# Cross-attention and FFN on one core: the split of the softmax into two half-precision planes dealt out anew between GpSimd, ScalarE and VectorE

### What is the reference?

```python
# x (4, 256, 256), ctx (4, 256, 128); 16 heads of 128
h  = layernorm(x)
q  = rmsnorm((h @ Wq).heads(16), gq)          # per head, over 128
k  = rmsnorm((ctx @ Wk).heads(16), gk)
v  = (ctx @ Wv).heads(16)
p  = softmax(q @ k.T / sqrt(128))             # 256 x 256 per head and batch
x  = x + (p @ v).merge() @ Wo
h  = layernorm(x)
h  = square(relu(h @ ternary(W_fc).T))        # 1024 wide
x  = x + rms_norm(h) @ ternary(W_proj).T
```

### Which lines change?

Before, head 0's values were normalised in place by GpSimd (`norm_p`), copied to the upper plane by ScalarE (`p_hi`) and subtracted by VectorE (`p_lo`); head 1's upper plane was written by GpSimd from the unnormalised values (`split_p_hi`), and VectorE made the factor 4096/sum (`rescale`) and the lower plane (`split_p_lo`). Now both heads go the second way, and GpSimd makes the factors, one tile each. `norm_p`, `p_hi` and `p_lo` are gone. The lists of all five engines are also put in new orders in the head and the tail; in the loop only the calls of this split change.

```diff
-        rs4 = sb("rs4", [P, QT])
+        rs4 = [sb(f"rs4{u}", [P, QT]) for u in range(2)]
 # GpSimd
-            def norm_p(n):
-                gp.wait_ge(rec_done[0], n + 1)
+            def split_p_hi(n, u):
+                gp.wait_ge(rec_done[u], n + 1)
+                wait_place(gp, n, u)
                 for t in range(QT):
-                    last = gp.tensor_scalar(Pr[0][:, t, :], Pr[0][:, t, :], rs[0][:, t:t + 1], UNIT,
+                    last = gp.tensor_scalar(planes(n, u, 0)[:, t], tiles_p(u)[:, t], rs[u][:, t:t + 1], UNIT,
                                             ALU.mult, ALU.mult)
-                last.then_inc(pn_done, 1)
+                last.then_inc(hi_done[u], 1)
+            def rescale(n, u):
+                gp.wait_ge(rec_done[u], n + 1)
+                if n >= 1:
+                    gp.wait_ge(lo_done[u], n)
+                gp.tensor_scalar(rs4[u][:, :], rs[u][:, :], UNIT, None, ALU.mult).then_inc(sc_done[u], 1)
...
             for i in range(HEAD, TAIL):
                 if i in W1_AT:
                     w1_home(W1_AT.index(i))
-                norm_p(i)
-                split_p_hi(i)
+                split_p_hi(i, 0)
+                rescale(i, 0)
+                split_p_hi(i, 1)
+                rescale(i, 1)
                 query_norms(i + 3)
...
 # ScalarE
-            def p_hi(n):
-                act.wait_ge(pn_done, n + 1)
-                wait_place(act, n, 0)
-                act.activation(planes(n, 0, 0), tiles_p(0), ACT.Copy).then_inc(hi_done[0], 1)
...
                 o_hi(i - 1, 0)
-                p_hi(i)
...
 # VectorE
             def recip(n, u):
                 dve.wait_ge(exp_done[u], n + 1)
                 if n >= 1:
-                    dve.wait_ge(hi_done[1] if u else pn_done, n)
+                    dve.wait_ge(hi_done[u], n)
+                    dve.wait_ge(sc_done[u], n)
                 dve.reciprocal(rs[u][:, :], su[u][:, :]).then_inc(rec_done[u], 1)
-            def p_lo(n):
-                dve.wait_ge(hi_done[0], n + 1)
-                dve.tensor_tensor(planes(n, 0, 1), tiles_p(0), planes(n, 0, 0), ALU.subtract).then_inc(lo_done[0], 1)
-            def rescale(n):
-                dve.wait_ge(rec_done[1], n + 1)
-                dve.tensor_scalar(rs4[:, :], rs[1][:, :], UNIT, None, ALU.mult).then_inc(sc_done, 1)
-            def split_p_lo(n):
-                dve.wait_ge(sc_done, n + 1)
-                dve.wait_ge(hi_done[1], n + 1)
+            def split_p_lo(n, u):
+                dve.wait_ge(sc_done[u], n + 1)
+                dve.wait_ge(hi_done[u], n + 1)
                 for t in range(QT):
-                    last = dve.scalar_tensor_tensor(planes(n, 1, 1)[:, t], tiles_p(1)[:, t], rs4[:, t:t + 1],
-                                                    planes(n, 1, 0)[:, t], ALU.mult, ALU.subtract)
-                last.then_inc(lo_done[1], 1)
+                    last = dve.scalar_tensor_tensor(planes(n, u, 1)[:, t], tiles_p(u)[:, t], rs4[u][:, t:t + 1],
+                                                    planes(n, u, 0)[:, t], ALU.mult, ALU.subtract)
+                last.then_inc(lo_done[u], 1)
...
                 maxes(i + 1, 0)
-                rescale(i)
...
                 o_lo(i - 1, 0)
-                p_lo(i)
+                split_p_lo(i, 0)
                 maxes(i + 1, 1)
-                split_p_lo(i)
+                split_p_lo(i, 1)
                 o_lo(i - 1, 1)
...
```

More of the change, by code:

```diff
@@ L466, in _ @@
             load_k(0)
+            load_q(0)
+            load_ctx(0)
             load_k(1)
-            load_ctx(0)
-            load_q(0)
+            load_wv(0)
             load_ctx(1)
-            load_wv(0)
+            load_q(1)
             load_k(2)
-            load_q(1)
+            load_wo(0)
+            load_q(2)
             load_wv(1)
-            load_q(2)
-            load_wo(0)
             load_q(3)
             load_k(3)
-            load_x(1)
+            load_wo(1)
             turn_q(0)
             load_q(4)
-            load_wo(1)
+            load_q(5)
+            load_x(1)
+            turn_q(1)
             load_k(5)
-            turn_q(1)
-            load_q(5)
             load_k(4)
+            load_q(6)
+            load_k(6)
             turn_q(2)
-            load_q(6)
             turn_p(0, 0)
             turn_p(0, 1)
-            load_k(6)
+            load_q(7)
             turn_q(3)
-            load_q(7)
             turn_p(1, 0)
-            turn_p(1, 1)
             load_ffn(0)
             load_k(7)
+            turn_p(1, 1)
             turn_q(4)
@@ L658, in _ @@
             ln_rstd(1, 0)
+            split_q_lo(0)
             split_k_hi(1)
-            split_q_lo(0)
-            split_k_hi(2)
+            gain_root()
             key_norms(0)
             split_k_lo(1)
-            gain_root()
+            split_k_hi(2)
             query_norms(0)
-            key_norms(1)
             split_q_hi(2)
             split_q_lo(2)
+            key_norms(1)
+            split_k_hi(3)
             split_q_hi(3)
-            split_k_hi(3)
             query_norms(1)
+            ctx_scaled(0)
+            key_norms(2)
             split_q_hi(4)
-            key_norms(2)
+            rescale(0, 0)
+            split_p_hi(0, 0)
             query_norms(2)
-            ctx_scaled(0)
-            norm_p(0)
-            split_p_hi(0)
+            rescale(0, 1)
+            split_p_hi(0, 1)
             split_q_hi(5)
-            query_norms(3)
             split_k_hi(4)
             key_norms(3)
+            split_k_hi(5)
+            split_q_hi(6)
+            query_norms(3)
             ctx_low(0)
[L683 to L686, removed]
+            split_k_hi(6)
             key_norms(4)
+            rescale(1, 0)
+            split_p_hi(1, 0)
+            ln_rstd(2, 1)
+            rescale(1, 1)
+            split_p_hi(1, 1)
             query_norms(4)
+            rescale(2, 0)
             split_q_hi(7)
-            split_k_hi(6)
-            norm_p(2)
-            split_p_hi(2)
+            split_p_hi(2, 0)
+            query_norms(5)
             key_norms(5)
[L694 to L697, removed]
+            split_p_hi(2, 1)
+            rescale(2, 1)
             split_k_hi(7)
+            split_p_hi(3, 0)
+            rescale(3, 0)
+            rescale(3, 1)
             query_norms(6)
+            split_p_hi(3, 1)
             key_norms(6)
@@ L715, in _ @@
                     ctx_scaled(CTX_AT[i + 1])
-            norm_p(27)
-            split_p_hi(27)
+            split_p_hi(27, 0)
+            rescale(27, 0)
+            rescale(27, 1)
             query_norms(30)
+            split_p_hi(27, 1)
             key_norms(30)
-            norm_p(28)
-            w2_home(0)
[L722 to L726, removed]
+            rescale(28, 0)
+            split_p_hi(28, 0)
+            query_norms(31)
+            key_norms(31)
+            split_p_hi(28, 1)
+            rescale(28, 1)
+            rescale(29, 0)
+            w2_home(0)
+            split_p_hi(29, 0)
             w2_home(1)
-            norm_p(30)
+            rescale(29, 1)
+            split_p_hi(29, 1)
+            split_p_hi(30, 0)
             w2_home(2)
-            w2_home(3)
-            split_p_hi(30)
-            norm_p(31)
+            rescale(30, 0)
+            rescale(30, 1)
+            split_p_hi(30, 1)
+            rescale(31, 0)
             gather(0)
+            split_p_hi(31, 0)
+            rescale(31, 1)
+            split_p_hi(31, 1)
             gather(1)
-            split_p_hi(31)
             gather(2)
             gather(3)
+            w2_home(3)
             gather(4)
@@ L904, in _ @@
             table()
+            ctx_hi(0, bS[0][:, 0:KT * P])
             split_q_hi(0)
-            ctx_hi(0, bS[0][:, 0:KT * P])
             x_hi(1)
             square_k(0)
+            ctx_hi(1, bS[1][:, :])
             wv_copy(0)
-            ctx_hi(1, bS[1][:, :])
+            ctx_hi(2, bS[0][:, KT * P:2 * KT * P])
+            wv_copy(1)
             square_q(0)
-            ctx_hi(2, bS[0][:, KT * P:2 * KT * P])
             square_k(1)
             q_hi(0)
-            wv_copy(1)
+            ww_hi(0)
             k_hi(0)
-            wv_copy(2)
-            ww_hi(0)
             square_q(1)
             ww_hi(1)
+            wv_copy(2)
             wv_copy(3)
-            square_q(2)
-            q_hi(1)
+            ww_hi(2)
             square_k(2)
             ctx_spread()
-            ww_hi(2)
+            q_hi(1)
+            ww_hi(3)
             exps(0, 0)
+            square_q(2)
             k_hi(1)
-            ww_hi(3)
+            ww_hi(4)
             exps(0, 1)
+            square_k(3)
             q_hi(2)
-            ww_hi(4)
-            p_hi(0)
+            ctx_copy(0)
+            ww_hi(5)
+            ww_hi(6)
             square_q(3)
-            square_k(3)
-            ctx_copy(0)
+            k_hi(2)
             exps(1, 1)
-            k_hi(2)
+            square_k(4)
```

(351 more changed lines are left out.)

25 lines of the change are left out of this document (3 added, 22 removed).

### What does the profiler show before the change?

How to read it: one execution, slowest core, us unless ns; L and a number is a source line. 1 busy time by engine, 2 the same in 40 slices (tenths; PEclk the granted TensorE clock), 3 DMA queues, 4 the chain that set the end, 5 groups by cost and what they waited for, 6 DMA issues and landing times.

```text
span 298.8 us, 7732 instructions
## 1 busy us (share of the span) xinstructions
PE 275.0 (92%) x2185; PEld 247.5 (83%) x2185; DVE 268.4 (90%) x711; ACT 262.3 (88%) x1133; POOL 225.3 (75%) x356
## 2 busy tenths in 40 slices
PE   6898688999999899999998999999989989899994
PEld 6887577999888788888987988889878877789984
DVE  3788799999999999999999999999997999977884
ACT  2598989999999899999998999999988998973761
POOL 4686787767888778899887888888998766554662
PEclk9999999999999999999999999999999999999999
DMA  6999669697665576766769767566555966520004
GB/s 192 340 208 252 142 114 250 135 237 121 106 113 97 99 110 116 120 103 126 106 123 144 141 93 136 86 130 108 105 101 112 179 109 120 91 40 1 0 3 140
DMA packets 116075, 37.74 MB, mean 126 GB/s; under 512 B 106304, under 2 KB 115520, under 8 KB 116032
## 3 DMA queue, kind: packets, MB, share of 16 engines
q1 hardware_dynamic: 115744, 37.24, 63.0%
q10 hardware_dynamic: 288, 0.00, 0.1%
HBM read 9.96 MB, written 1.05 MB: 37 GB/s over the span
## 4 chain that ended last, share of the span: by engine, by line
DVE 21%; POOL 21%; PE 17%; DMA 15%; issue 12%; ACT 10%; SPq 2%; POOLq 0%; ACTq 0%; DVEq 0%
DMA T<-Wqr 5%; DVE Q L1497 4%; DMA TQ<-Q 4%; POOL rr L623 4%; POOL Pr L560 3%; DMA Wkr<-in_L_xattn_Wk 3%; POOL rr L635 3%; DVE nb L1509 3%; PE bS L1247 3%; POOL Pq L568 2%; DVE kn L1489 2%; DMA T<-Pq 2%; ACT Pr L823 2%; POOL wbig L608 2%; POOL Wor L610 1%
## 5 line engine op out<-in xcount | busy, mean ns | idle before, releaser
L823 ACT ACTIVATE Pr<-bS,nb 128x256 f32<-128x256 f32 x128 | 68.9, 624 | 0.1
L1509 DVE TENSOR_REDUCE nb<-bS 128x2 f32<-128x512 f32 x64 | 43.2, 677 | 0.9 <-PE bS L1065 0.8
L823 ACT ACTIVATION_READ_ACCUMULATOR Pr<-bS,nb 128x1 f32 x128 | 44.0, 357 | 0.0
L1063 PE MATMUL bO<-T,ch 128*128 128x256 f16 x128 | 35.0, 273 | 8.7 <-DVE Ol L1473 6.3
L1063 PE MATMUL bY<-WWh,Oh 128*128 128x256 f32 x128 | 39.3, 307 | 0.2 <-DVE Ol L1473 0.2
L635 POOL TENSOR_TENSOR rr<-sse,mhalf 128x4 f32<-128x4 f32 x32 | 37.4, 1169 | 2.7
L785 ACT ACTIVATE sqj<-bB 128x128 bf16<-128x128 f32 x128 | 37.4, 404 | 1.0 <-PE bB L1065 0.9
L836 ACT ACTIVATE Oh<-bO 128x256 fp32r<-128x256 f32 x64 | 33.3, 521 | 5.6 <-PE bO L1065 5.1
L560 POOL TENSOR_SCALAR Pr<-Pr,rs 128x256 f32<-128x256 f32 x64 | 31.7, 495 | 8.7 <-DVE rs L1516 3.9
L1063 PE MATMUL bS<-kh,TQ 128*128 128x256 f16 x128 | 35.1, 274 | 1.8 <-DMA TQ<-Q 1.6
L623 POOL TENSOR_TENSOR rr<-sse,mhalf 128x4 f32<-128x4 f32 x32 | 34.2, 1068 | 2.7
(11 more groups left out here) (230 smaller groups left out, 1129.9 us busy)
## 6 DMA issues: line engine op xcount, KB each, us to landing
Wqr<-in_L_xattn_Wq SPq DMA_DIRECT2D x8, 256.0 KB, 4.0
Wor<-in_L_xattn_Wo SPq DMA_DIRECT2D x2, 1024.0 KB, 7.7
Wkr<-in_L_xattn_Wk SPq DMA_DIRECT2D x8, 128.0 KB, 4.2
Wvr<-in_L_xattn_Wv SPq DMA_DIRECT2D x2, 512.0 KB, 6.9
WvT<-in_L_ffn_W_fc SPq DMA_DIRECT2D x1, 1024.0 KB, 6.3
Wor<-in_L_ffn_W_proj SPq DMA_DIRECT2D x1, 1024.0 KB, 5.4
out<-xn SPq DMA_DIRECT2D x4, 256.0 KB, 2.2
xt<-in_x SPq DMA_DIRECT2D x1, 768.0 KB, 7.6
```

The costliest lines, as they stand in the source:

```text
L823: last = act.activation(Pr[u][:, t, :], bS[u][:, t * SKV:(t + 1) * SKV], ACT.Exp, bias=nb[u][:, t:t + 1], scale=1.0, accum_out=su[u][:, t: ...
L1063: pe.matmul(dst, sth, mvh, start=start, stop=False, **kw)
L1509: dve.tensor_reduce(nb[u][:, :], bS[u][:, :].rearrange("p (t k) -> p t k", t=QT), AX.X, ALU.max, negate=True).then_inc(nb_done[u], 1)
```

### How long did it take before?

| | us |
|---|---|
| median of 3 runs (lowest to highest) | 299.96 (298.65 to 302.64) |
| the profiled execution's own time | 300.61 |
| its span in the trace | 298.8 |
| TensorE busy | 275.0 (92%) |
| VectorE busy | 268.4 (90%) |
| ScalarE busy | 262.3 (88%) |
| GpSimd busy | 225.3 (75%), 356 instructions |

### What did the forecast say?

No engine has much room mid-kernel; GpSimd's added multiplications cost +4.9 us (120 to 200 us) and +3.5 us (200 to 235 us), less perhaps 4 to 5 us given back elsewhere: net +4 us, 304 us, range 297.5 to 310.5.

### Did it help?

Slower: a run takes 2.9% more time than it did.

The changed kernel takes 308.95 us (median of 4, 308.22 to 312.69), the kernel before, run beside it, 300.96 us (298.65 to 302.64). The ratio is 1.029, with a 95% interval of 1.024 to 1.034: 7 to 10 us slower. The profiled execution of the changed kernel is the slowest of the four, 312.69 us with a span of 310.9 us. TensorE's granted clock fell to 0.79 in it from 23 to 31 us and is full from 31 to 238 us, so shifts ahead of the loop are read from it with care.

What follows compares the result with a forecast made beforehand.

Steps and rivals of the forecast that it cites:

- GpSimd had no room in the middle of the kernel: 120 to 200 us: of GpSimd's 11.3 idle us only about 3.5, 0.3 us per pair, real slack; 200 to 235 us: full.
- The factors' size: GpSimd, 120 to 235 us: two small multiplications cost 0.76 us per pair; +4.9 us to 200 us, then +3.5 us.
- the last five pairs: 200 to 235 us, about five pairs with GpSimd full: the added multiplications cost +3.5 us.
- What the rest of the change gives back: Start, 45 to 120 us and behind 235 us: freed ScalarE and one hop less give back perhaps 4 to 5 us.
- this rival: Factors between plane writes delay second head's transposes; nothing given back outside the middle: 309 us; slower by over 2%: 0.38.
- VectorE hardly moves: VectorE, per pair: one subtraction of 0.70 us becomes two of 0.47 us, a tiny one goes; nearly nothing.

### Why was the prediction right about GpSimd and wrong about what comes back?

The main cause of the outcome is the time that the 64 factors hold GpSimd, which had little time left. With the factors left out the changed kernel takes 300.09 us, and with 64 unused multiplications of the same size in their places, which wait for nothing and for which nothing waits, 309.08 us; the change itself takes 308.95 us. What the factors' waits add is not told from nothing: the ratios to the kernel before are 1.022 (1.016 to 1.028) with the unused operations and 1.029 (1.024 to 1.034) with the factors, about 2 us apart, and their intervals overlap.

**That GpSimd had no room in the middle of the kernel.** Right. The prediction counted the gaps of 0.06 to 0.1 us between its instructions as used time and found 0.3 us of slack per pair where the busy share, 86%, suggests 1 us; the waits for other engines in the trace, 3.5 us from 120 to 200 us, are just that. In the changed kernel GpSimd shows 70.91 of these 80 us busy and waits 0.3 us for others. Two idle operations per pair added to the kernel before cost it 10.8 us.

**The factors' size.** Near in the sum, partly by luck. The prediction took 0.38 us each from the row of a 128x4 operation, 0.76 us per pair, and 8.4 us for the stretch from 120 to 235 us (its 3.5 us for the last five pairs should be 3.8 by its own price). A factor takes 0.23 us and a gap of 0.09 us, 0.64 us per pair. Worked with that, its sum for the stretch is 11 x 0.64 less 3.5, and 5 x 0.64: 6.7 us. Against the kernel with no factor the idle operations cost 7.2 us in pairs 15 to 29 (101.6 to 108.8 us), and 1.6 us in pairs 8 to 15 (51.7 to 53.3 us), where the prediction saw room and named no cost. The price per pair was too large, the first pairs of the loop were left out, and that other GpSimd work grows some 4 us longer beside the added operations was not foreseen; in all 8.4 us were named and 9.0 us measured.

**What the rest of the change gives back.** This is the step that failed, in size and in place. The prediction let the freed ScalarE, and one hop less before the transposes, give back 4 to 5 us at the start, from 45 to 120 us and behind 235 us, and nothing in between. All that the change brings apart from the factors (32 copies off ScalarE, one hop less, 32 factors off VectorE, the new orders) is worth 1.1 us: 300.09 against 301.18 us beside it, ratio 0.9946 (0.9906 to 0.9986). And what comes back does so in the middle: from the query norms of pair 15 to those of pair 29 (124 to 228 us of the kernel before) the kernel before takes 103.9 us, the changed kernel without the factors 101.6 and the changed kernel 108.2. So these 14 pairs grew by 4.3 us where the prediction's way of reckoning gives 7.1 (14 x 0.76 less 3.5; 8.4 up to 235 us), and the rest of the kernel, forecast 4 to 5 us shorter, makes up the other 3.7 us of the 8.0 between the medians, by difference. These stretches are of one execution each. Why nothing comes back at the start and the end is open; the old orders put back change the whole time by 0.9 us only.

ScalarE's 79.19 busy us of 80 did not by themselves set the pace: without the factors its busy time fell from 262.3 to 250.2 us, and the kernel gained 1.1. That VectorE stood right behind it is a reading of the rows, not tried by itself: from pair 8 to pair 29 VectorE is busy 148.6 of 155.3 us before and 149.4 of 153.3 without the factors, where it has the largest share of the chain, 30%.

So +4 us was forecast and +8 came. The time, 308.95 us, lies in the range and close to the 309 us that the prediction gave for nothing given back outside the middle. That closeness is in part luck: this rival put no gain into the middle and no loss outside it, and the two offset each other. The reason it gave, the delay of the second head's transposes by the factors queued between the plane writes, was not tried by itself; the unused operations, which stand in the same places of GpSimd's list, give nearly the same time without any factor to wait for.

**That VectorE hardly moves.** Right: without the factors its busy time is 268.9 us against 268.4 before, with two subtractions for head 0 in place of one longer one and no factor; with the factors on GpSimd it is 272.2 us. But VectorE was near its limit too. With both factors made by VectorE the kernel takes 305.3 us, 5.2 us more than without them, and VectorE has 44% of the chain.

**The new orders.** The prediction gave them no number of their own. Put back, with the new split kept, they change the time by 0.9 us (308.0 against 308.95, and 304.4 against 305.3 with the factors on VectorE), not told from nothing.

### What carries over to other kernels?

Count an engine's room as the time of its real waits, not as one less its busy share: many short instructions with 0.08 us between them fill a GpSimd that shows 89%. Where several engines are all nearly full, taking work off the busiest one can bring little (here 1.1 us for 32 copies), while work added to a full one costs most of its time, however small each operation is: of 9.0 us put into pairs 15 to 29 the kernel paid 7.2, and of some 20 us put into the whole kernel 9.0, as the rest went into GpSimd's waits. Unused operations of the same size, added to the old kernel or put in the place of the suspect, tell occupancy from waiting.

### What did the runs show of the hardware?

Some of GpSimd's multiplications lengthened beside VectorE's subtractions. In the changed kernel, rows of VectorE's timeline, and one row of GpSimd's, cut to a window of 0.1 us:

```profile
143.49 0.87 DVE L1526 SCALAR_TENSOR_TENSOR Pq<-Pr,rs,Pq 128x256 f16<-128x256 f32 x2
...
144.96 0.89 DVE L1526 SCALAR_TENSOR_TENSOR Pq<-Pr,rs,Pq 128x256 f16<-128x256 f32 x2
```

```profile
143.67 0.96 POOL L560 TENSOR_SCALAR Pq<-Pr,rs 128x256 f16<-128x256 f32 x1
```

The plane write, 0.48 us by its median, took 0.96 us while VectorE ran two subtractions, from 143.49 to 144.36 us, that read both operands from SBUF. The Trainium skill says on its page SBUF — State Buffer, in the section Who interferes with whom, that a VectorE instruction with two SBUF inputs contends with a GpSimd instruction that reads SBUF, since its second input comes through an interface that both share; the trace agrees in that the write doubles there. The query norms' small multiplication, from 145.03 us beside the next two subtractions, took 0.55 us; in the kernel with no factor it takes 0.31 us on average. From 70 to 225 us the changed kernel's 80 plane writes average 0.53 and 0.52 us against 0.48 us with the factors on VectorE, some 3.5 us in all, and these small multiplications 0.46 against 0.30 us, some 3 us, while its query roots average 1.07 against 1.14 us, 1.5 us less. With the two idle operations in the kernel before, whose split is the old one, the small multiplication averages 0.51 against 0.36 us without them, so the new split is not needed for it. No run took the subtractions away, so how much of the end is their doing is open.

A 128x2 multiplication takes GpSimd 0.23 us, and a 128x256 one 0.48 us: 128 times the elements for twice the time, and some 0.09 us pass after either before the next one starts. Small operations are dear here.
